# First layer: logits over all 128 rows with a block per graph, rounding step on ScalarE, engine orders laid anew

## The diff under test

The 32 rows of a graph's queries go into a tile of their own, 128 rows by 128 columns, that is zero in the rows of the other three graphs, so the logit matmul reads all 128 rows of `lhs` and of `keys`. VectorE writes these blocks in four instructions of 32 rows a group; the tile is cleared once at the start and lies over the space of `w1_t` and `w2`, whose loads wait for the last logits. The rounding step (`minus_hi`) goes from VectorE to ScalarE, as scale times value plus a bias that is worked out once. The steps in the slots of the four engines are put in another order, some at another distance; the second layer's slots follow the first one's at other places.

```diff
--- before.py
+++ after.py
@@ -181,6 +181,7 @@
         pool.memset(k.strip_hi[:, :], 0.0).then_inc(strip_cleared, 1)
         pool.memset(k.strip_lo[:, :], 0.0).then_inc(strip_cleared, 1)
         pool.memset(k.ones_rows[:, :], 1.0).then_inc(k.constants_set, 1)
+        pool.memset(k.lhs[:, :, :, :], 0.0).then_inc(k.lhs_cleared, 1)
         pool.memset(k.minus_half[:, :], -0.5).then_inc(k.constants_set, 1)
         pool.memset(k.ones[:, :], 1.0 / (k.hid1 * P)).then_inc(k.constants_set, 1)
         pool.memset(k.norm_words[:, :], 0.0).then_inc(k.always, 1)
@@ -268,6 +269,7 @@
             dve.tensor_tensor(rounded(k.fold_lo[:, heads[0]:heads[-1] + 1, :]), view[:, :, 0:P],
                               k.fold_hi[:, heads[0]:heads[-1] + 1, :], ALU.subtract).then_inc(k.folded, 1)
         dve.wait_ge(bias_steps, 6)
+        dve.tensor_tensor(k.minus_bias[:, :], k.qk_bias[:, :], k.minus_low[:, :], ALU.mult).then_inc(bias_steps, 1)
         dve.wait_ge(k.strip_made, k.STRIP_MADE)
 
     def late_constants(dve):
@@ -306,6 +308,7 @@
 
     def sync(sp):
         start_loads([(k.w1[:, :, :], w["L1_gnn_W1"].rearrange("d (c h) -> d c h", c=HC))], w1_loaded, sp)
+        sp.wait_ge(before["spread"], k.graphs)
         sp.wait_ge(before["feat_made"], k.graphs)
         start_loads(w2_loads, w2_loaded, sp)
         start_loads(gate_loads, k.gate_loaded, sp)
...
@@ -485,7 +488,7 @@
     feats_added, tanh_made = k.sem("feats_added"), k.sem("tanh_made")
     norm = norm_of(k, 0)
     PER = 2 * QUAD
-    span = dict(first=-PER, tail_from=GRAPHS - PER, last=GRAPHS + 2 * PER, follows=[])
+    span = dict(first=-4, tail_from=GRAPHS - PER, last=GRAPHS + 9, follows=[])
 
     def graph(it, c, offset):
 
@@ -574,10 +577,9 @@
             pe.wait_ge(lhs_made, g + 1)
             pe.wait_ge(keys_made, g + 1)
             wait(pe, masked, b)
-            rows = slice(W * q, W * (q + 1))
             for half in range(2):
                 hs = slice(half * H // 2, (half + 1) * H // 2)
-                mm = pe.matmul(z_ps[:, hs, :], rounded(lhs[rows, j, :]), rounded(keys[rows, j, hs, :]),
+                mm = pe.matmul(z_ps[:, hs, :], rounded(lhs[:, j, q, :]), rounded(keys[:, j, hs, :]),
                                start=True, stop=True)
             mm.then_inc(spread, 1)
 
@@ -609,9 +611,9 @@
         def slot(t):
             it, c = divmod(t, PER)
             turn_probs(it, c, -3)
+            turn_adj(it, c, 1)
             logits(it, c, 1)
-            turn_adj(it, c, 1)
-            queries_keys(it, c, 2)
+            queries_keys(it, c, 3)
             turn_x(it, c, 4)
             features(it, c, -1)
             mix(it, c, -3)
@@ -670,6 +672,15 @@
             wait(act, mix_made, b - 1)
             act.activation(probs_t[r % 2][:, :, :], turn_ps[:, :, :], ACT.Copy).then_inc(probs_copied, 1)
 
+        def minus_high(it, c, offset):
+            g, _ = group(it, c, offset)
+            if g is None:
+                return
+            act.wait_ge(qk_made, g + 1)
+            after_last(act, g, (k.bias_steps, 7))
+            act.activation(rounded(minus_hi[:, :]), misc_ps[:, 0:P], ACT.Identity, scale=k.minus_low[:, 0:1],
+                           bias=k.minus_bias[:, 0:1]).then_inc(high_made, 1)
+
         def mask(it, c, offset):
             g, j = group(it, c, offset)
             if g is None:
@@ -687,37 +698,46 @@
 
         def slot(t):
             it, c = divmod(t, PER)
-            copy_adj(it, c, 0)
+            round_x(it, c, 3)
             copy_features(it, c, -2)
+            gate(it, c, -7)
             copy_probs(it, c, -3)
-            gate(it, c, -7)
             mask(it, c, 1)
-            normalise(it, c, -10)
-            round_x(it, c, 3)
             exponential(it, c, -1)
-            leak(it, c, 0)
+            minus_high(it, c, 3)
+            copy_adj(it, c, 1)
+            leak(it, c, 1)
+            normalise(it, c, -9)
 
         return slot
 
     def vector(dve):
-        def halves(it, c, offset):
-            g, j = group(it, c, offset)
+        def pair_rows(it, c, offset):
+            g, _ = group(it, c, offset)
             if g is None:
                 return
             qk, pair = misc_ps[:, 0:P], misc_ps[:, P:2 * P]
-            dve.wait_ge(qk_made, g + 1)
-            dve.tensor_scalar(rounded(minus_hi[:, :]), qk, k.qk_bias[:, 0:1], k.minus_low[:, 0:1],
-                              ALU.add, ALU.mult).then_inc(pair_steps, 1)
-            dve.wait_ge(pair_steps, 3 * g + 1)
+            dve.wait_ge(high_made, g + 1)
             dve.scalar_tensor_tensor(out=pair, in0=qk, scalar=k.qk_bias[:, 0:1], in1=minus_hi[:, :],
                                      op0=ALU.add, op1=ALU.add).then_inc(pair_steps, 1)
-            dve.wait_ge(pair_steps, 3 * g + 2)
+            dve.wait_ge(pair_steps, 2 * g + 1)
             wait(dve, keys_made, g)
             dve.tensor_scalar(key_rows[:, :], pair, k.is_key[:, 0:1], k.is_query[:, 0:1],
                               ALU.mult, ALU.add).then_inc(pair_steps, 1)
+
+        def query_blocks(it, c, offset):
+            g, j = group(it, c, offset)
+            if g is None:
+                return
+            pair = misc_ps[:, P:2 * P]
+            dve.wait_ge(pair_steps, 2 * g + 1)
             wait(dve, spread, QUAD * (g - 1))
-            dve.tensor_scalar(rounded(lhs[:, j, :]), pair, k.is_query[:, 0:1], k.is_key[:, 0:1],
-                              ALU.mult, ALU.add).then_inc(lhs_made, 1)
+            after_last(dve, g, (k.lhs_cleared, 1))
+            for q in range(QUAD):
+                rows = slice(W * q, W * (q + 1))
+                last = dve.tensor_scalar(rounded(lhs[rows, j, q, :]), pair[rows], k.is_query[rows, 0:1],
+                                         k.is_key[rows, 0:1], ALU.mult, ALU.add)
+            last.then_inc(lhs_made, 1)
 
         def maximum(it, c, offset):
             b, _, _, r, _ = graph(it, c, offset)
@@ -792,13 +812,14 @@
             if (it, c) == (0, 3):
                 prepare["late_constants"](dve)
             add_mask(it, c, 0)
-            low_x(it, c, 2)
             maximum(it, c, -1)
+            pair_rows(it, c, 2)
+            moments(it, c, -9)
+            degrees(it, c, 1)
+            low_x(it, c, 3)
+            add_features(it, c, -7)
             total_of(it, c, -2)
-            add_features(it, c, -7)
-            degrees(it, c, 2)
-            moments(it, c, -8)
-            halves(it, c, 2)
+            query_blocks(it, c, 2)
             halve_gate(it, c, -7)
 
         return slot
@@ -816,7 +837,7 @@
             g, j = group(it, c, offset)
             if g is None:
                 return
-            pool.wait_ge(pair_steps, 3 * g + 3)
+            pool.wait_ge(pair_steps, 2 * g + 2)
             wait(pool, spread, QUAD * (g - 1))
             pool.tensor_tensor(rounded(keys[:, j]), key_rows[:, :].unsqueeze(1).to_broadcast([P, H, P]),
                                k.own_head[:, :].unsqueeze(2).to_broadcast([P, H, P]), ALU.mult).then_inc(keys_made, 1)
@@ -837,10 +858,10 @@
 
         def slot(t):
             it, c = divmod(t, PER)
-            spread_keys(it, c, 1)
-            subtract(it, c, -1)
-            divide(it, c, -2)
-            deviation(it, c, -9)
+            spread_keys(it, c, 2)
+            subtract(it, c, 0)
+            deviation(it, c, -8)
+            divide(it, c, -1)
 
         return slot
     return dict(
@@ -881,7 +902,7 @@
     hid_made, hid_scaled, hid_silu = k.sem("hid_made1"), k.sem("hid_scaled"), k.sem("hid_silu")
     out_made, bias_added = k.sem("out_made1"), k.sem("bias_added1")
     norm = norm_of(k, 1)
-    span = dict(first=-3, tail_from=GROUPS - 4, last=GROUPS + 4, follows=[8, 9, 10, 11, 12, 12, 12, 12])
+    span = dict(first=-3, tail_from=GROUPS - 4, last=GROUPS + 4, follows=[9, 11, 11, 11, 11, 11, 11, 11])
 
     def tensor(pe):
         def aggregate(g):
...
@@ -1631,7 +1653,7 @@
                 score=4 * H * P,
                 probs0=H * P, x_pair=4 * Q, probs1=H * P,
                 feat=2 * H * P,
-                y0=Q, lhs=2 * P, bias=2 * P,
+                y0=Q, bias=2 * P,
                 fold_hi=H * P, fold_lo=H * P,
                 strips=2 * (P + 3 * QUAD * H),
                 w1=Q, w1_t=Q, w2=k.hid1 * P)
@@ -1655,7 +1677,7 @@
     k.gate_rows = at["tiles"].take(P)
     space = at["x_pair"].again()
     k.x_hi, k.x_lo = k.rounded_at("x_hi", space, 2, QUAD, P), k.rounded_at("x_lo", space, 2, QUAD, P)
-    k.lhs = k.rounded_at("lhs", at["lhs"].again(), 2, P)
+    k.lhs = k.rounded_at("lhs", over("w1_t", "w2"), 2, QUAD, P)
     space = at["bias"].again()
     k.bias_pair, k.ones_rows = k.rounded_at("bias_pair", space, P), k.rounded_at("ones_rows", space, P)
     k.fold_hi = k.rounded_at("fold_hi", at["fold_hi"].again(), H, P)
...
```

(49 more changed lines are left out.)

## What the kernel has to compute

```python
def _L0_gnn_ref(feats, adj_mat, fc_w, fc_b, q_w, q_b, k_w, k_b, fp_w, fp_b):
    feat_proj = (feats @ fc_w + fc_b).reshape(bs, n, HEADS, dim).transpose(0, 2, 1, 3)
    q = feat_proj @ q_w + q_b
    k = feat_proj @ k_w + k_b
    logits = q + jnp.swapaxes(k, -1, -2)
    masked = logits + (1.0 - adj_mat[:, None]) * NEG
    masked = jax.nn.leaky_relu(masked, negative_slope=0.01)
    attn = jax.nn.softmax(masked, axis=-1)
    out = attn @ feat_proj
    out = out.transpose(0, 2, 1, 3).reshape(bs, n, HEADS * dim)
    out = out @ fp_w + fp_b + feats
    return jax.nn.sigmoid(out)
...
x = _layernorm(x + _L0_gnn_ref(x, adj, ...), axis=-1)
x = _layernorm(x + _L1_gnn_ref(x, adj, ...), axis=-1)
x = _layernorm(x + _L2_gnn_ref(x, adj, ...), axis=-1)
x = _layernorm(x + _L3_gnn_ref(x, adj, ...), axis=-1)
```

## The kernel as it stood

| what | before |
|---|---|
| median of three runs (lowest to highest), us | 1381.42 (1379.2 to 1383.84) |
| the profiled execution, us | 1379.85 |
| its span, us | 1377.8 |
| busy TensorE / its weight loads, us | 1304.4 / 1138.1 |
| busy VectorE / ScalarE / GpSimd, us | 1110.1 / 1053.0 / 971.0 |
| last logit matmul of the first layer starts, us | 745.2 |
| mean granted TensorE clock, share of full speed | 0.983 |

### Profiler output for the unedited kernel

One profiled execution on the slowest core, in us unless ns is written; L12 is line 12 of the kernel. 1 busy time (PEld: TensorE's weight loads), 2 busy tenths in 40 slices (PEclk: granted clock), 3 DMA queues, 4 the chain that ended last, 5 costly groups with the idle time before them and its releaser, 6 DMA issues. The chain is left out here.

```text
span 1377.8 us, 26119 instructions
## 1 busy us (share of the span) xinstructions
PE 1304.4 (95%) x8904; PEld 1138.1 (83%) x8904; DVE 1110.1 (81%) x2494; ACT 1053.0 (76%) x1635; POOL 971.0 (70%) x970
## 2 busy tenths in 40 slices
PE   4999999999999999999999899999999999999894
PEld 3788888888888888888887799999999999988783
DVE  3888888888888888888887577777777878789996
ACT  1688888888888888888887556666666888878886
POOL 0678787878787878787887455555555677658887
PEclk8799999999999999999999999999999999999997
DMA  8100000000000000000000100000000000001112
GB/s 245 55 16 9 16 12 13 16 9 17 9 16 9 16 9 16 9 16 9 16 16 1 28 1 1 1 1 1 1 2 1 1 2 1 2 24 54 55 55 61
DMA packets 43729, 29.13 MB, mean 21 GB/s; under 512 B 2896, under 2 KB 39504, under 8 KB 43600
## 3 DMA queue, kind: packets, MB, share of 16 engines
q1 hardware_dynamic: 41872, 27.40, 6.9%
q10 hardware_dynamic: 1728, 0.08, 0.1%
HBM read 19.08 MB, written 8.39 MB: 20 GB/s over the span
## 5 line engine op out<-in xcount | busy, mean ns | idle before, releaser
L835 POOL TENSOR_TENSOR work<-work,softmax_words 128x1024 f32<-128x1024 f32 x128 | 242.7, 1896 | 138.3 <-DVE softmax_words L728 138.3
L605 PEld LDWEIGHTS psum<-work 128*128 128x128 f32 x2048 | 249.4, 192 | 12.0 <-ACT work L671 2.8
L605 PE MATMUL psum<-work 128*128 128x128 f32 x2048 | 250.6, 276 | 2.3 <-ACT work L671 2.3
L812 POOL TENSOR_TENSOR work<-work,softmax_words 128x1024 f32<-128x1024 f32 x128 | 242.9, 1898 | 3.5 <-DVE softmax_words L764 3.5
L427 ACT ACTIVATE x_all<-work,norm_words 128x128 f32<-128x128 f32 x512 | 209.8, 484 | 22.6 <-POOL norm_words L420 22.6
L728 DVE TENSOR_REDUCE softmax_words<-work 128x8 f32<-128x1024 f32 x128 | 155.9, 1218 | 65.9 <-ACT work L686 65.8
L656 ACT ACTIVATE work<-psum 128x1024 f32<-128x1024 f32 x128 | 131.2, 1025 | 73.8 <-PE psum L605 73.4
L787 DVE TENSOR_TENSOR work<-psum,work 128x1024 f32<-128x1024 f32 x128 | 155.0, 1211 | 7.4 <-ACT work L679 5.5
L640 ACT ACTIVATE work<-work 128x1024 f32<-128x1024 f32 x128 | 135.1, 1055 | 27.3 <-POOL work L835 25.0
L761 DVE TENSOR_REDUCE softmax_words<-work 128x8 f32<-128x1024 f32 x128 | 154.9, 1210 | 0.0
L418 POOL TENSOR_TENSOR norm_words<-norm_words,minus_half 128x4 f32<-128x4 f32 x128 | 132.7, 1037 | 10.7
(11 more groups left out here) (169 smaller groups left out, 3006.2 us busy)
## 6 DMA issues: line engine op xcount, KB each, us to landing
work<-in_adj SPq DMA_DIRECT2D x32, 256.0 KB, 2.9
out<-x_all SPq DMA_DIRECT2D x32, 256.0 KB, 2.3
work<-in_L_gnn_fc_w SPq DMA_DIRECT2D x1, 512.0 KB, 4.1
work<-in_L_gnn_fp_w SPq DMA_DIRECT2D x1, 512.0 KB, 6.1
x_all<-in_x SPq DMA_DIRECT2D x1, 512.0 KB, 7.7
work<-in_L_gnn_W SPq DMA_DIRECT2D x2, 256.0 KB, 3.0
work<-in_L_gnn_W SPq DMA_DIRECT2D x2, 128.0 KB, 2.7
work<-in_L_gnn_b SPq DMA_DIRECT2D x2, 64.0 KB, 3.2
```

Source lines behind the costliest of these rows:

```text
L605: mm = pe.matmul(out_ps[:, q, :], probs_t[r % 2][:, h, :], feat[:, r % 2, h, :], start=False, stop=(h == H - 1 and q == QUAD - 1))
L812: pool.tensor_tensor(score[:, r], score[:, r], recip[:, r % 2, :].unsqueeze(2).to_broadcast([P, H, P]), ALU.mult).then_inc(probs_made, 1)
L835: pool.tensor_tensor(score[:, r], score[:, r], neg_max[:, r % 2, :].unsqueeze(2).to_broadcast([P, H, P]), ALU.add).then_inc(shifted, 1)
```

## Expected

TensorE bounds the first layer: 22.7 - 2.2 = 20.5 us a group, VectorE then equally full; with 0.8 us of gaps 21.3, so 32 x (22.7 - 21.3) = 45 us off 1381. Likeliest 1336 us, range 1316 to 1360.

## Measured

The kernel now needs 4.1% less time.

The changed kernel takes 1324.91 us (median of four runs, 1322.48 to 1326.97) against 1382.63 us of the kernel before, timed beside it. The ratio is 0.9587, with a 95% interval of 0.9561 to 0.9613: 57.7 us less.

What follows compares the result with a forecast made beforehand.

Steps and rivals of the forecast that it cites:

- The main cause: First layer, TensorE: logit matmuls on 32 rows cost idle time around them; over 128 rows 0.35 us a graph would go.
- its way to a slower kernel: First layer: narrow blocks make VectorE late for query and key matmuls, TensorE waits 2.5 us a group; 1390 us, slower 0.05.
- The logits, 1.4 us a group expected: First layer, TensorE: logit matmuls over 128 rows take 0.47 us a graph instead of 0.82, saving 1.4 us a group.
- The bias matmul, 0.78 us a group expected: First layer, TensorE: with features added before the sum of exponentials, the bias matmul loses its 0.78 us wait for the gate.
- VectorE, 20.5 us a group expected: First layer: four query blocks add at most 1.2 us, the rounding step's 0.41 us leaves; VectorE reaches 20.5 us a group.
- Gaps of 0.8 us over the fullest engine: First layer: engines run ahead of each other but not without gaps, 0.8 us a group, making 21.3 us.
- the 2.2 us a group that were to go on TensorE: First layer: logit and bias matmul savings together take TensorE from 22.7 to 20.5 us a group.
- The loop of exponential, leak, maximum and subtraction, expected to open: First layer: the leak one graph further ahead opens this loop, so engines can run ahead of each other; no separate size.

## Looking back

### Why the prediction was right

The time lies where it was forecast to lie, 11 us under the likeliest value of 1336 us and inside 1316 to 1360. The main cause is the one named, with a condition that the forecast did not see. The new orders that this condition asks for are part of the change, but the sum has no term for it, and in so far the hit is luck.

**The main cause.** In the changed kernel TensorE sets the pace of the first layer, and its logit matmul on 32 rows cost it idle time that the matmul on 128 rows does not have. With the logits of the changed kernel put back on 32 rows, everything else kept, the kernel took 1361.9 us instead of 1324.9: 37.0 us of the 57.7 are this part's, given the new orders. In that run TensorE's loads stood idle 2.1 us a group of four graphs ahead of and behind the logits, with no wait that the profile names; with 128 rows 0.35 us were left. The other 20 us or so (1382.2 to 1361.9) come with the new orders and the move of the rounding step, less what the four blocks cost VectorE. The Trainium skill, page TensorEngine Tiling (Array Packing), section Key Properties, says that changing the tiling mode drains TensorE; the trace agrees, with 0.17 us of idle at the change from 128 rows to 32 and 0.36 us at the change back, though it shows the idle time and not the draining itself.

**What the forecast had not seen: the two parts need each other.** It called TensorE the limit of the kernel before and added the gains up. The 128-row logits put into the kernel before by themselves made it slower, 1419.4 us against 1382.2. There, as the timelines read, the pace went through TensorE up to the query and key matmuls and then through VectorE: query step, mask, maximum, sum, addition of the features, gate, halving, and the bias matmul that TensorE waits for. The four blocks lengthened that part from 6.0 to 7.4 us, and TensorE waited 2.05 us a group at the bias matmul where it had waited 0.78, and 0.91 us ahead of the logits for the keys that GpSimd spreads. The prediction had named narrow blocks that make VectorE late as its way to a slower kernel, with a wait of 2.5 us at the query and key matmuls; with the new orders that wait is next to nothing. It came, at 2.2 us a group, when the leak alone was put back to its old place in the changed kernel (1453.3 us). Two of the new orders are shown to be needed beside the blocks, the leak ahead and the early addition of the features; the early addition was not tried in the kernel before.

**The logits, 1.4 us a group expected.** The forecast counted 0.47 us a graph in place of 0.82. The measured gain, against the changed kernel with logits on 32 rows, is 1.1 us a group. Ahead of the query and key matmuls a graph did get the 0.35 us (0.58 us in place of 0.93). Behind the logits of one graph in four 0.33 us of idle stayed, and 0.3 us a group came back as a wait of the bias matmul, which with 32 rows was under 0.1 us.

**The bias matmul, 0.78 us a group expected.** Its wait fell to 0.32 us. The addition of the features ahead of the sum of the exponentials is worth more than that difference: put back behind the sum, it made the bias matmul wait 1.26 us and the kernel take 1364.6 us, 39.7 us more, although no engine had more to do.

**VectorE, 20.5 us a group expected.** It was busy 332.89 of 342.60 us in the window, at 20.7 us a group 20.2 us. The four blocks took 1.6 us a group instead of 0.4, as expected, and the rounding step was gone with 0.4 us.

**Gaps of 0.8 us over the fullest engine: the term that was mis-sized.** The forecast put TensorE at 20.5 us a group, added 0.8 us of gaps and came to 21.3; the layer took 20.74, 0.24 us over the 20.5, and the 0.32 us still waited at the bias matmul are more than that. So no further gaps came, although VectorE was busy 97% of the time. 32 x 0.56 = 18 us, more than the 11 by which the time came out lower; the group of before had also been taken as 22.7 from a window, where the whole layer has 22.57 (32 x 0.15 = 5 us the other way). Two errors partly cancel: of the 2.2 us a group that were to go on TensorE 1.8 went (22.57 to 20.74), and the 0.8 us of gaps were too many.

**The loop of exponential, leak, maximum and subtraction, expected to open.** It opened, but that is a condition and no gain of its own: in the kernel before, the leak ahead alone brought 0.3% (1379.4 us, ratio 0.9972); together with the 128-row blocks it brought 24.5 us of the 37.2 back (1393.7 us); and the changed kernel with the loop closed again took 1453.3 us. TensorE's granted clock was 0.95 there, but where it was 1.00 a group still took 24.30 us, so about 113 of the first layer's 129 us more come without the lower clock. The new place of the rounding step was not tried by itself.

### What to carry to other kernels

A small matmul that uses a part of the rows between matmuls that use all of them can cost idle TensorE time around it, here 0.53 us for each pair of logit matmuls. Filling its operand with zeros to 128 rows took most of that idle away, and a weight load took 191 ns instead of 183; but whoever writes the larger operand pays, here 1.2 us a group on VectorE. When several engines are each over 80% busy, as here, the pace can be a path that passes through two or three of them, and relieving one while burdening another can go the wrong way until the orders are changed too. So take one part of a change at a time and read where the waits reappear: the same 37 us came as a loss in the old orders and as a gain in the new ones.

### What the runs showed of the hardware that had not been expected

Four VectorE instructions of 32 rows by 128 from PSUM took 1.64 to 1.67 us back to back, 0.4 us each, as much as one of 128 rows (0.405 us). Four statistics instructions of 128 by 128 in the same loop, 0.27 us each, took 0.83 us together, so these overlapped and the narrow ones did not; why is not shown. TensorE's granted clock stayed at 1.00 in the first layer with its busy time at 326 of 363.5 us (128-row blocks in the kernel before), and was 0.95 with 323 of 363.5 us (the leak put back); what made the difference is open.
